# Gather indices kept in SBUF over four passes, and convolution stores moved from GpSimd to SyncE

## The diff under test

The index tile is allocated once around the four passes, and only the first pass loads it; the other three get no source and no wait. In the first two convolutions SyncE stores a tile behind each row load, from a buffer of eight tiles, and GpSimd's part is empty.

```diff
-def sum_messages_phase(nc, k, name, table, acc, steps, src_dram, weight_dram, width, root=None):
+def sum_messages_phase(nc, k, name, table, acc, steps, index, src_dram, weight_dram, width, root=None):
...
-        index = m.sb("index", [P, NGROUP * U], I32)
...
-            pool.wait_ge(index_in, 16)
+            if src_dram is not None:
+                pool.wait_ge(index_in, 16)
...
-            sp.dma_start(index[:], src_dram[:, 0:NGROUP * U]).then_inc(index_in, 16)
+            if src_dram is not None:
+                sp.dma_start(index[:], src_dram[:, 0:NGROUP * U]).then_inc(index_in, 16)
...
-        y_out = None if normal else m.sb("y_out", [P, 4, D])
+        y_out = None if normal else m.sb("y_out", [P, SLOTS, D])
...
+            def store_tile(t):
+                sp.wait_ge(y_made, t + 1)
+                sp.dma_start(table_out[t * P:(t + 1) * P, :], y_out[:, t % SLOTS, :]).then_inc(stored[t % SLOTS], 16)
...
+                elif t >= SLOTS:
+                    store_tile(t - SLOTS)
...
+            else:
+                for t in range(NTP - SLOTS, NTP):
+                    store_tile(t)
+                for s in range(SLOTS):
+                    sp.wait_ge(stored[s], (NTP + SLOTS - 1 - s) // SLOTS * 16)
...
-                    if t >= 4:
-                        dve.wait_ge(stored[t % 4], t // 4 * 16)
-                    to = y_out[:, t % 4, :]
+                    if t >= SLOTS:
+                        dve.wait_ge(stored[t % SLOTS], t // SLOTS * 16)
+                    to = y_out[:, t % SLOTS, :]
...
-                else:
-                    pool.wait_ge(y_made, t + 1)
-                    pool.dma_start(table_out[t * P:(t + 1) * P, :], y_out[:, t % 4, :]).then_inc(stored[t % 4], 16)
-            if not normal:
-                for s in range(4):
-                    pool.wait_ge(stored[s], (NTP + 3 - s) // 4 * 16)
...
+        edges = ExitStack()
+        index = Mem(nc, edges, "edges").sb("index", [P, NGROUP * U], I32)
...
-                sum_messages_phase(nc, k, f"{name}a", table_in, acc, sum_steps, src_dram, None, D, (w_root, bias, root_dram, row_stats))
+                sum_messages_phase(nc, k, f"{name}a", table_in, acc, sum_steps, index, src_dram if name == "l1a" else None, None, D, (w_root, bias, root_dram, row_stats))
...
-            sum_messages_phase(nc, k, "l2a", table_0, acc, sum_steps, src_dram, weight_dram, D + 1)
+            sum_messages_phase(nc, k, "l2a", table_0, acc, sum_steps, index, None, weight_dram, D + 1)
...
+        edges.close()
```

More of the change, by code:

```diff
@@ L2321, in graph_conv_phase @@
         res_loaded = [m.sem(f"res_loaded{s}") for s in range(SLOTS)]
-        stored = [m.sem(f"stored{s}") for s in range(4)]
+        stored = [m.sem(f"stored{s}") for s in range(SLOTS)]
         turned, aggT_made, summed, y_summed = (m.sem(n) for n in ("turned", "aggT_made", "summed", "y_summed"))
@@ L2508, in _ @@
         def _(pool):
-            for t in range(NTP):
-                if normal:
+            if normal:
+                for t in range(NTP):
                     pool.wait_ge(high_made, t + 1)
```

## The computation

```python
def _graph_conv(x, src, dst, W_rel, b, W_root):
    agg = jax.ops.segment_sum(x[src], dst, num_segments=N)
    return agg @ W_rel + b + x @ W_root
h = elu(_graph_conv(x, ...)); h = elu(_graph_conv(h, ...)); h = elu(_graph_conv(h, ...))
x = layernorm(x + h)
# the next layer, cut to its aggregation
msgs = edge_vals[:, None] * x[edge_src]
agg = segment_sum(msgs, edge_dst, num_segments=N)
```

## Where the time went without the edit

| what | us |
|---|---|
| median of 3 runs (lowest to highest) | 8349.84 (8339.62 to 8362.3) |
| the profiled execution: time, span | 8344.37, 8342.6 |
| GpSimd busy, share of the span | 5501.9, 66% |
| TensorE busy, share of the span | 4909.4, 59% |
| first and last gather of pass l1ba start at | 3688.5, 4667.3 |
| first and last store of convolution l1bc on GpSimd start at | 4686.5, 4741.1 |
| wait of the first gather for its indices, passes l1aa, l1ba, l1ca, l2a | 226.5, 10.4, 10.9, 20.5 |

### Profiler output for the unedited kernel

The page is one execution under the profiler, slowest core; times in us unless marked ns, Lnnn a source line. Parts: engine busy times, 40 slices in busy tenths (PEclk is TensorE's granted clock), DMA queues, the critical chain, the costliest instruction groups (busy, mean ns, idle before and its releaser), DMA issues. The chain is left out here.

```text
span 8342.6 us, 83489 instructions
## 1 busy us (share of the span) xinstructions
PE 4909.4 (59%) x17596; PEld 3782.0 (45%) x17597; DVE 3812.1 (46%) x6764; ACT 1028.3 (12%) x2857; POOL 5501.9 (66%) x5858
## 2 busy tenths in 40 slices
PE   4455565555562666666666666666566666455554
PEld 3344444344452554555545555455444453344443
DVE  5566665566665222242222422225222236566666
ACT  2000003000003000020000200003333323000003
POOL 5777754777733777757777577775777750777770
PEclk7677777787786887888877888788677787777776
DMA  5444433444424443344433444334333334444441
GB/s 177 133 119 117 117 84 109 118 119 117 117 60 151 133 132 105 105 139 133 134 105 105 136 133 135 106 105 145 109 105 105 105 96 134 130 119 119 119 118 65
DMA packets 499012, 982.41 MB, mean 118 GB/s; under 512 B 121598, under 2 KB 303930, under 8 KB 498177
## 3 DMA queue, kind: packets, MB, share of 16 engines
q0 software_dynamic: 274784, 746.53, 32.0%
q1 hardware_dynamic: 155901, 176.58, 6.7%
q10 hardware_dynamic: 68080, 56.84, 2.1%
HBM read 889.06 MB, written 97.65 MB: 118 GB/s over the span
## 5 line engine op out<-in xcount | busy, mean ns | idle before, releaser
L1578 POOL DMA_INDIRECT l1aa_messages<-table,l1aa_index x784 | 741.1, 945 | 465.0 <-issue 238.5
L1578 POOL DMA_INDIRECT l2a_messages<-table,l2a_index x784 | 741.2, 945 | 259.0 <-issue 238.5
L1578 POOL DMA_INDIRECT l1ca_messages<-table,l1ca_index x784 | 741.2, 945 | 249.4 <-issue 238.5
L1578 POOL DMA_INDIRECT l1ba_messages<-table,l1ba_index x784 | 741.2, 945 | 248.9 <-issue 238.5
L1205 POOL DMA_INDIRECT l3a_messages<-table_h,l3a_index x782 | 745.1, 953 | 238.2 <-issue 237.0
L1205 POOL DMA_INDIRECT l0aa_messages<-table_h,l0aa_index x782 | 743.4, 951 | 238.2 <-issue 238.2
L1205 POOL DMA_INDIRECT l0ba_messages<-table_h,l0ba_index x782 | 743.2, 950 | 238.2 <-issue 238.2
L1742 PE MATMUL l1aa_sums<-l1aa_messages,l1aa_member 128*128 x1952 | 584.4, 461 | 457.1 <-SPq L1587 449.4
L1742 PE MATMUL l2a_sums<-l2a_messages,l2a_member 128*128 x1952 | 612.5, 484 | 400.5 <-ACT l2a_messages L1626 396.7
L1742 PE MATMUL l1ba_sums<-l1ba_messages,l1ba_member 128*128 x1952 | 584.6, 462 | 364.0 <-SPq L1587 359.5
L1742 PE MATMUL l1ca_sums<-l1ca_messages,l1ca_member 128*128 x1952 | 585.3, 462 | 362.1 <-SPq L1587 358.2
(11 more groups left out here) (649 smaller groups left out, 6998.7 us busy)
## 6 DMA issues: line engine op xcount, KB each, us to landing
table<-l_acc SPq DMA_DIRECT2D x10, 1280.0 KB
l2b_xin<-table SPq DMA_DIRECT2D x100, 128.0 KB, 2.0
l1aa_messages<-table,l1aa_index POOLq DMA_INDIRECT x784, 2.8
l1ba_messages<-table,l1ba_index POOLq DMA_INDIRECT x784, 2.7
l1ca_messages<-table,l1ca_index POOLq DMA_INDIRECT x784, 2.8
l2a_messages<-table,l2a_index POOLq DMA_INDIRECT x784, 2.7
l0aa_messages<-table_h,l0aa_index POOLq DMA_INDIRECT x782, 3.0
l0ba_messages<-table_h,l0ba_index POOLq DMA_INDIRECT x782, 2.9
```

The source lines that it names most:

```text
L1578: pool.indirect_dma_start(out=ring4[:, g % ROUND, j, 0:D], out_offset=None, in_=table, in_offset=bass.IndirectOffsetOnAxis(ap=index[:, g * ...
```

## Forecast, written ahead of the run

GpSimd's gathers were taken to bound the passes, leaving gains only at borders: 8349.8 - 11.4 (index loads) - 3 (stores) = 8335 us, 8 in 10 between 8317 and 8350 us.

## On the chip

About level: a run takes 0.23% less time than it did.

The changed kernel takes 8326.48 us (median of 14 runs, 8322.94 to 8330.05) against 8345.69 us for the kernel before (median of 14, 8339.62 to 8362.3): 19.2 us less, a ratio of 0.9977 with a 95% interval of 0.9970 to 0.9985. That is faster beyond the noise, and still inside 0.3%. The profiled execution took 8327.66 us, its span is 8325.9 us.

What follows compares the result with a forecast made beforehand.

Steps and rivals of the forecast that it cites:

- GpSimd's gathers bound the passes, so the change acts only at the borders: In the four passes: GpSimd issues 784 gathers at 945 ns each, 979 us a pass; only borders can change.
- The index load costs 11.4 us at three borders: Heads of passes two to four: removed load saves 3.7, 4.2 and 3.5 us, together 11.4 us, nearly all on the path.
- Moving the stores gives 1.6 us at each of two borders, 3 us together: Behind the first two convolutions: VectorE idles 7.57 us, against 5.96 us where SyncE already stores; about 1.6 us back each.
- Taking GpSimd's 0.54 us a tile out of the loop brings nothing: Tile loop, 1.1 us a tile: TensorE, VectorE and ScalarE busy for most of it, GpSimd for half; no gain.
- SyncE's stores between its loads could slow the loop to the third convolution's pace, 37 us: First two convolutions' tile loop: stores wait between row loads, loads stretch 69.5 against 51.1 us; 8372 us; slower 0.03.

## Afterwards

### Why the prediction was right, and where it was wrong

The kernel became 19.2 us faster (8326.48 against 8345.69 us, ratio 0.9977 with an interval of 0.9970 to 0.9985). Half of it comes from the stores, and most of that half is the drain that GpSimd runs at the end of a block: 4.14 us behind 50 stores, with all engines waiting, at the ends of the first two convolutions. With the stores moved to SyncE and nothing else, the kernel took 8334.99 us, 8.9 us less than 8343.93 us, the median of the kernel before in the runs of that comparison. The other half is the index load at the head of three passes: with the indices kept and the stores left on GpSimd, the kernel took 8335.35 us, 8.6 us less than that same median. A border below is the stretch from a convolution's last result to the next pass's first gather, and the silence is VectorE's, from its last instruction of the convolution to its first of the next pass.

- *GpSimd's gathers bound the passes, so the change acts only at the borders.* Right. A gather takes 945 ns before and after, and the first and last gather of the second pass are 979 us apart in both.
- *The index load costs 11.4 us at three borders.* The mechanism was right, the term a little too large. The traces show 3.68, 4.22 and 3.54 us from the start of the block to the first gather before, and 0.66 to 0.68 us after. The prediction took off the whole interval and forgot that GpSimd needs 0.67 us from the barrier to its first gather in any case: 9.4 us is left.
- *Moving the stores gives 1.6 us at each of two borders, 3 us together.* This is the term that was most mis-sized: the traces show 4.65 us at each, 9.3 us. The step named no cause. It compared the silence of 7.57 us with the 5.96 us at the border where SyncE stores already, and took the difference. It noted that the last store there is larger, but gave that no price: it is of 1024 KB and issued at 5837.0, and SyncE comes to its drain at 5842.0, while the 128 KB stores of the other two land in 2.0 us. So that border was no measure of what SyncE needs behind a small store: there the silence is 2.9 us. The direct evidence stood in the trace of before, a drain of 4136 ns on GpSimd at the end of the block. Leaving out only that drain, with all stores on GpSimd, shortened the silence from 7.58 to 3.42 us, and the time from the first gather of one pass to that of the next by 4.0 and 4.2 us at the two borders. The kernel's time fell by 5.5 us, with an interval that holds 8 us as well as nothing, so the drain's share rests on the traces.
- *Taking GpSimd's 0.54 us a tile out of the loop brings nothing.* Right: 54.5 and 54.6 us from first to last result before, 55.0 and 54.4 us after. With GpSimd storing 42 of 50 tiles and SyncE the last eight, the kernel was as fast as with all on SyncE (8326.22 and 8326.48 us).
- *SyncE's stores between its loads could slow the loop to the third convolution's pace, 37 us.* They did not. The median issue of a load rose from 328 to 432 ns, but the stretch from the first to the last load of the second convolution grew only from 51.1 to 52.7 us.

The sum of 14.4 us, from 11.4 and 3, lay nearer to the 19.2 us than its terms deserved: one was 2 us too large, the other 6 us too small. The forecast of 8335 us was too high by another 4.1 us because it started from the median of three runs, 8349.84 us, where fourteen gave 8345.69 us.

The Trainium skill, in "DMA: Bandwidth & Descriptors", section "Issuing engine by pattern", gives simple loads and stores to SyncE and says that its hardware path "is generally faster". The traces agree only weakly: the last store of a convolution landed 2.0 us behind its issue on GpSimd and 1.7 us on SyncE, but the medians of all 50 are 2.4 and 2.3 us in the two convolutions on GpSimd, and 2.5 us on SyncE. The difference of the last store is small beside the drain, which is what the move mainly saved.

One difference is not put to the change. In the profiled pair the third convolution, which the change does not touch, was 2.4 us shorter after. In the profile with only the drain left out, whose third convolution and index loads are those of before, the stretch from the third pass's first gather to the fourth's was 3.1 us shorter too (1090.8 against 1093.9 us). So that stretch differs by this much between executions without the change; why is open.

### What to carry to other kernels

Read what every engine's sequencer does at the end of a block, not only the instructions that count as busy: the costliest entry of the borders behind the first two convolutions was a drain that no busy row shows. GpSimd's drain was long behind its transfers (4.14 us behind 50 stores), so give the last transfers of a block to an engine whose drain is short, or let GpSimd finish early; how many transfers GpSimd issues before then did not matter here. And size a border by what the engine still needs after the change, not by the whole interval or by another border with different stores.

### What the runs showed of the hardware

GpSimd's drain grew with the transfers that it had issued in the block: 34 ns without any work, 3482 ns behind 42 stores and 4136 ns behind 50, or (4136 - 3482) / 8 = 82 ns a store between these two. At that price 50 stores and the 34 ns come to 4.13 us, so the three lie on one line. It came behind the wait for the landed stores, so it is no wait for their data; what it does in this time no run shows. In the third convolution, where GpSimd issues 50 additions and no transfer, the record is 827 ns, but it begins beside the last addition, which takes 0.73 us itself. Whether it goes on in proportion for more stores was not tried; behind the indirect transfers of the gather passes it does not. There it is a record of 24.19 us, at the end of the first pass before:

```profile
L1578 POOL DMA_INDIRECT l1aa_messages<-table,l1aa_index x784: 942/946/958, 2625.0 to 3603.6; - x196
...
L1539 POOLq DRAIN  x1: 24192/24192/24192, 3589.6 to 3589.6; - x1
...
L1539 DVEq DRAIN  x1: 432/432/432, 3612.4 to 3612.4; - x1
L1539 SPq EVENT_SEMAPHORE  x1: 17/17/17, 3614.0 to 3614.0; - x1
```

It begins while gathers are still being issued: the last starts at 3603.6 and takes 0.95 us, so some 9.2 us of it come after, behind 784 gathers (784 times 82 ns would be 64 us). It ends at 3613.8, one us after VectorE's (3612.4 and 0.43 us). So there, too, GpSimd's drain is the last to arrive, in both kernels; whether leaving it out would pay was not tried.
